# Softmax sums of the last chunk taken straight from the exponentials in a gated cross-attention block

## The chip, the cores and the metric

The kernel runs on all 8 cores of one Trainium2 chip, one batch element on each. The time is that of the slowest core, in device microseconds; the number to predict is the median over runs of the changed kernel.

## The reference, cut to what matters

```python
# per batch element: x [224, 512], context [750, 512], 16 heads of 32
q, c = layer_norm(layernorm(x)), layer_norm(context)
Q, K, V = q @ Wq + bq, c @ Wk + bk, c @ Wv + bv
attn = softmax(Q @ K.T * 32**-0.5)          # per head, [224, 750]
x = x + tanh(g_xattn) * ((attn @ V) @ Wo + bo)
W1, W2 = ternary(W1), ternary(W2)           # round(W / mean|W|), clipped to -1..1
h = relu(layernorm(x) @ W1.T + b1)          # [224, 2048]
x = x + tanh(g_ffn) * (h @ W2.T + b2)
```

The softmax needs, for each head and query, the exponentials times V, and the sum of the exponentials over the 750 keys, by which the first is divided.

## The kernel before, in words

Every engine has a list of steps written out by hand (SP_STEPS, PE_STEPS, ACT_STEPS, DVE_STEPS, POOL_STEPS); an engine does its own list in that order, and semaphores hold a step until what it needs is done. A step has a kind and a number, as fold.39.

The 16 heads are worked on in four chunks of four heads. The 750 keys of a chunk are taken in three parts of 250 (two tiles of 125), so there are twelve groups, pv.0 to pv.11, three to a chunk; pv.9, pv.10 and pv.11 are the last chunk. Each group goes through these steps:

- expo.4g to expo.4g+3 on TensorE (L692): the logits of one head, keys by queries, two products into one of three banks of ps_exp. The step waits until the exponential three steps earlier has left its bank (exp_done).
- expo.4g to expo.4g+3 on ScalarE (L862): the exponentials, to a ring of eight slots called probs, which lies in the tile work. Each slot holds two key tiles, 125 x 448 in float32. A slot is written again only when the group two back has been used: the first exponential of a group waits for pv_done.
- fold.i on VectorE or GpSimd (L372): adds the two key tiles of slot i, into a ring of eight slots called folds, which lies in the tile wk_parts.
- acc.i on VectorE or GpSimd (L382): adds fold i to the fold (or accumulation) four earlier, that is, the same head's in the group before.
- pv.g on TensorE: eight products of V with the exponentials (L711; two key tiles, four heads, each head in a column strip of 32), and then the sums: products of a block of ones with the folds (L729), four for a group. If the next group's folds are to be added on (adds_up), the group has no sums of its own: they come with the next group. If the group's slots are not folded at all (is_folded is false), the sums are eight products of ones with the exponentials themselves (L722). Every product is float32, and the trace has two records for each. At the end of a group pv_done is raised.

So before, groups 9 and 10 are added together: pv.9 has no sums, pv.10 has four, from acc.40 to acc.43, and pv.11 has four, from fold.44 to fold.47.

When a chunk's three groups are done, take.2c and take.2c+1 on VectorE (two halves of the queries) compute the reciprocal of the sums (L1003) and the product with it (L1005). o.i on ScalarE (L870) and o_lo.i on VectorE (L1010) split the result into two float16 parts, and op0.c and op1.c on TensorE project it. TensorE's pv.9 waits for take.4 and take.5, as all chunks share the bank ps_pv.

Then op.0 on VectorE (L1028) adds the projection to the residual. It waits for op0.3 and for xb.0 on GpSimd (L1110), the add of the gated bias (L1107). On GpSimd's list xb.0 stands behind fold.38, 36, 37, 40, 44 and two clips of ternary weights (L406). After op.0 one thing follows another: statistics, power, normalization, transposes (L764), their split (L886), and the feed-forward part: two layers on TensorE (L777, L556), each for two halves of the queries. The code before the change:

## Time and profile before

| | |
|---|---|
| median of 3 runs | 146.4 us (145.97 to 150.54) |
| the profiled execution | 147.51 us, span of its slowest core 145.7 us |
| TensorE busy | 125.7 us, 86% of the span |
| VectorE busy | 112.3 us, 77% |
| ScalarE busy | 97.1 us, 67% |
| GpSimd busy | 49.6 us, 34% |
| chain that ended last, by engine | TensorE 47%, VectorE 20%, ScalarE 12%, issue 7%, DMA 6%, GpSimd 4% |

Times in the rows count from the start of the span of core 2, the slowest. A busy share is an average over stages that different engines limit; the chain that ended last says which one limits where. PE is TensorE's products, DVE is VectorE, ACT ScalarE, POOL GpSimd. Products are pipelined and their ends are modelled, so the start of the next product is the better measure of how long a set of products holds TensorE.

### The profile page before, as it was taken

How to read it: one execution, taken by the hardware profiler on the slowest of the kernel's cores; microseconds unless marked ns; L12 is line 12 of the kernel's file. 1: busy time of each engine (PE TensorE's matmuls, PEld its weight loads, DVE VectorE, ACT ScalarE, POOL GpSimd, SP SyncE). 2: the span in 40 equal slices, each digit the busy share in tenths (PEclk: the TensorE clock that was granted, in tenths of full speed). 3: DMA queues.
4: the chain of work that ended last, by engine and by line, in shares of the span. 5: the costliest groups of instructions: out<-in, count | busy, mean ns of one | idle time of the engine just before them, and what ended most of it. 6: DMA issues, size and time to landing. Idle time of an engine off the chain costs nothing.

```text
span 145.7 us, 3369 instructions; the slowest of 8 cores (142.8 to 145.7 us)
## 1 busy us (share of the span) xinstructions
PE 125.7 (86%) x1274; PEld 93.4 (64%) x1274; DVE 112.3 (77%) x260; ACT 97.1 (67%) x192; POOL 49.6 (34%) x69
## 2 busy tenths in 40 slices
PE   4924987879999698999999899997868799999992
PEld 4924964549644276756875566654424599999991
DVE  2338697997989967799989999999958985945411
ACT  3004999878856508999997999898998467650000
POOL 3013522118830007902091547007097567000000
PEclk9998799999999959999999999999999999999999
DMA  4899999999998799100597000200000100001111
GB/s 91 159 248 284 380 279 291 270 407 305 286 221 201 233 277 297 43 0 0 126 305 178 9 0 0 63 4 2 0 0 15 53 7 0 4 0 32 36 32 32
DMA packets 5704, 18.82 MB, mean 129 GB/s; under 512 B 1246, under 2 KB 2142, under 8 KB 4664
## 3 DMA queue, kind: packets, MB, share of 16 engines
q1 hardware_dynamic: 5304, 17.46, 42.2%
q0 software_dynamic: 384, 1.15, 3.3%
q8 instruction: 10, 0.16, 0.4%
q14 instruction: 6, 0.05, 0.1%
HBM read 15.06 MB, written 0.46 MB: 107 GB/s over the span
## 4 chain that ended last, share of the span: by engine, by line
PE 47%; DVE 20%; ACT 12%; issue 7%; DMA 6%; POOL 4%; SPq 2%; DVEq 0%; ACTq 0%; POOLq 0%
PE ps_fill L556 29%; PE ps_fill L777 9%; DMA work<-ctx_in 6%; PE ps_score L664 5%; ACT work L862 4%; DVE row_max L983 3%; DVE wk_parts L372 2%; DVE o_norm L1003 2%; ACT x_normed L880 2%; DVE stats L935 2%; DVE wk_parts L382 2%; PE ps_pv L711 2%; PE ps_exp L692 2%; SPq L505 1%; POOL w_ternary L406 1%
## 5 line engine op out<-in xcount | busy, mean ns | idle before, releaser
L983 DVE TENSOR_REDUCE row_max<-ps_score 112x2 f32<-112x750 f32 x32 | 29.9, 935 | 5.0 <-PE ps_score L664 4.9
L862 ACT ACTIVATE work<-ps_exp 125x448 f32<-125x448 f32 x48 | 23.2, 547 | 2.3 <-PE ps_exp L692 1.0
L556 PE MATMUL ps_fill<-wv_parts,ctx_t 128*125 128x256 f16 x144 | 19.4, 288 | 0.0
L556 PE MATMUL ps_fill<-ctx_t,wk_parts 128*128 128x375 f16 x96 | 17.2, 323 | 1.8 <-DVE wk_parts L467 1.2
L556 PEld LDWEIGHTS ps_fill<-wv_parts,ctx_t 128*125 128x125 f16 x144 | 16.6, 143 | 1.7 <-issue 1.7
L372 POOL TENSOR_TENSOR wk_parts<-work 125x224 f32<-125x224 f32 x16 | 11.5, 740 | 17.8 <-DVE wk_parts L382 17.0
L880 ACT ACTIVATE x_normed<-w_raw 128x1024 f32<-128x1024 f32 x16 | 16.9, 1056 | 0.1
L391 ACT ACTIVATE w_raw<-w_raw,inverse_scale 128x1024 int32<-128x1024 f32 x15 | 16.9, 1156 | 0.0
L692 PE MATMUL ps_exp<-q_stack,k_stack 100*128 100x224 f16 x96 | 14.3, 262 | 0.9 <-ACT work L862 0.7
L556 PE MATMUL ps_fill<-w_raw,work 128*112 128x256 f16 x128 | 14.1, 273 | 0.0
L664 PE MATMUL ps_score<-k_stage,q_stage 32*112 32x375 f16 x64 | 11.9, 368 | 2.5 <-DVE row_max L983 2.3
L556 PEld LDWEIGHTS ps_fill<-w_raw,work 128*112 128x112 f16 x128 | 13.9, 130 | 0.0
L556 PEld LDWEIGHTS ps_fill<-ctx_t,wk_parts 128*128 128x128 f16 x96 | 8.6, 97 | 8.0 <-issue 2.5
L777 PE MATMUL ps_fill<-x_t,w_ternary 128*128 128x112 f16 x256 | 12.9, 213 | 0.7 <-ACT x_t L886 0.7
L777 PEld LDWEIGHTS ps_fill<-x_t,w_ternary 128*128 128x128 f16 x256 | 12.7, 98 | 0.9 <-issue 0.9
L711 PE MATMUL ps_pv<-work,values 125*32 125x224 f32 x192 | 11.6, 358 | 1.0 <-DVE o_norm L1005 0.9
L692 PEld LDWEIGHTS ps_exp<-q_stack,k_stack 100*128 100x128 f16 x96 | 7.7, 106 | 6.3 <-ACT work L862 3.0
L589 PE MATMUL ps_fill<-ident 128*128 128x128 f16 x120 | 9.8, 262 | 2.0 <-POOL ident L1070 2.0
L894 ACT ACTIVATE k_stack<-ps_fill,b_cols 128x112 f32<-128x112 f32 x32 | 8.7, 355 | 4.2 <-PE ps_fill L777 4.2
L372 DVE TENSOR_TENSOR wk_parts<-work 125x224 f32<-125x224 f32 x32 | 11.4, 382 | 0.0
L589 PEld LDWEIGHTS ps_fill<-ident 128*128 128x128 f16 x120 | 9.7, 123 | 2.1 <-POOL ident L1065 2.0
L664 PEld LDWEIGHTS ps_score<-k_stage,q_stage 32*112 32x112 f16 x64 | 4.0, 122 | 10.6 <-DVE row_max L983 7.5
(124 smaller groups left out, 207.5 us busy)
## 6 DMA issues: line engine op xcount, KB each, us to landing
w_raw<-w1t SPq DMA_DIRECT2D x4, 1024.0 KB, 20.3
w_raw<-w2t SPq DMA_DIRECT2D x4, 1024.0 KB, 9.6
k_stack<-k_stage POOLq DMA_DIRECT2D x12, 93.8 KB, 7.8
k_stack<-k_stage SPq DMA_DIRECT2D x12, 93.8 KB, 4.6
w_raw<-w_k SPq DMA_DIRECT2D x2, 512.0 KB, 11.7
w_raw<-w_q SPq DMA_DIRECT2D x2, 512.0 KB, 13.1
w_raw<-w_v SPq DMA_DIRECT2D x2, 512.0 KB, 17.7
w_raw<-w_o SPq DMA_DIRECT2D x2, 512.0 KB, 15.3
```

The lines of the kernel that those rows point to most:

```text
L372: on.tensor_tensor(folds[:, i % PROBS, :], probs[:, i % PROBS, 0:NQ], probs[:, i % PROBS, NQ:2 * NQ], ALU.add).then_inc(step_done["fold", ...
L391: done = on.activation(frm.bitcast(I32), frm, ACT.Copy, scale=scale)
L556: done = pe.matmul(out_ap, left(a, c), right(b, c), start=first and n == 0, stop=last and n == total - 1)
L589: pe.matmul(ps_fill[:, 1, 0:P] if i < 2 else ps_exp[:, 2, 0:P], ident16[:, :], ident16[:, :], start=True, stop=True)
L664: pe.matmul(ps_score[0:HQ, b, 0:KH], q_stage[rows, 0, c, tile(t)], k_stage[rows, 0, c, half(s)], start=True, stop=True, tile_position=(HD ...
L692: last = pe.matmul(ps_exp[0:rows, i % 3, t % 2 * NQ:(t % 2 + 1) * NQ], k_stack[0:STACK_ROWS, h, t * KR:t * KR + rows], q_stack[0:STACK_ROW ...
L711: last = pe.matmul(ps_pv[HD * j:HD * (j + 1), 0:NQ], values[:, 2 * u + k, c * P + j * HD:c * P + (j + 1) * HD], probs[:, (HC * i + j) % PR ...
L777: last = pe.matmul(bank[:, j * HQ:(j + 1) * HQ], w1q[:, k, chunk(4 * g + j)], x_t[:, part, k, tile(t)], start=not part and not j and not k ...
L862: on.activation(probs[:, i % PROBS, :], ps_exp[0:KR, i % 3, 0:2 * NQ], ACT.Exp, scale=EXP_SCALE).then_inc(exp_done, 1)
L880: on.activation(x_z_flat[:, :], piece_of(w1_raw if i < 8 else w2_raw, i), ACT.Abs, accum_out=abs_sum[:, i:i + 1]).then_inc(piece_summed, 1)
L894: last = on.activation(f1_lift[:, i % RING, j * HQ:(j + 1) * HQ], bank[:, j * HQ:(j + 1) * HQ], ACT.Relu, bias=b1_col[:, c:c + 1])
L983: on.tensor_reduce(row_max[:, c, t, s, 2 * pair:2 * pair + 2], ps_score[0:HQ, :, 0:KH], AX.X, ALU.max) \
```

## The change

Folds 40 to 47 and accumulations 40 to 43 leave the lists. With no accumulation 40, pv.9 takes its own four sums from folds 36 to 39; with no folds 40 to 47, pv.10 and pv.11 take eight sums each straight from the exponentials. The reciprocal of a take becomes a step of its own, recip.i, and the take that is left waits for pv_done too. A constant EARLY is added, which lets the first scores use another bank; it is 0, and then scores, maxima and their waits are as before.

```diff
 DVE_STEPS
-    o_lo.3 thr.1 take.4 take.5 fold.42 fold.43 fold.39 o_lo.4 fold.41 acc.43 acc.41 o_lo.5 acc.42 fold.45 acc.40
-    fold.46 fold.47 take.6 o_lo.6 take.7 op.0 st2.0 o_lo.7 refine2.0 norm2.0 clip.7 op.1 yt_lo.0 st2.1 clip.8
+    fold.34 acc.33 acc.34 o_lo.2 o_lo.3 thr.1 recip.4 take.4 recip.5 take.5 fold.39 o_lo.4 o_lo.5 recip.6 take.6
+    o_lo.6 recip.7 take.7 op.0 st2.0 o_lo.7 refine2.0 norm2.0 clip.7 op.1 yt_lo.0 st2.1 clip.8 refine2.1 f1_hi.0
 POOL_STEPS
-    fold.14 fold.21 clip.3 acc.19 acc.22 fold.24 clip.2 fold.28 fold.26 fold.38 fold.36 fold.37 fold.40 fold.44 clip.5
-    clip.6 xb.0 xb.1 pow2.0 x2b.0 pow2.1 clip.14 x2b.1 clip.10
+    fold.14 fold.21 clip.3 acc.19 acc.22 fold.24 clip.2 fold.28 fold.26 fold.38 fold.36 fold.37 clip.5 clip.6 xb.0
+    xb.1 pow2.0 x2b.0 pow2.1 clip.14 x2b.1 clip.10
...
+EARLY = 0
...
+        def score_banks(i):
+            return ps_exp if i < EARLY and i % 2 else ps_score
+
+        def before_score(i):
+
+            return i - 2 if i < EARLY or i == EARLY and i % 2 == 0 else i - 1
...
-                    if i:
-
-                        pe.wait_ge(max_taken, i)
+                    if before_score(i) >= 0:
+                        pe.wait_ge(max_taken, before_score(i) + 1)
...
-                elif kind == "take":
-
+                elif kind == "recip":
                     c, t = i // 2, i % 2
                     dve.wait_ge(pv_done, 3 * c + 3)
                     if c >= 2:
-
                         dve.wait_ge(o_split, i - 3)
                     on.reciprocal(o_norm[:, c % 2, tile(t)], ps_pv[:, NQ + t * HQ:NQ + (t + 1) * HQ]).then_inc(o_recip, 1)
+                elif kind == "take":
+                    c, t = i // 2, i % 2
+                    dve.wait_ge(pv_done, 3 * c + 3)
                     dve.wait_ge(o_recip, i + 1)
```

TensorE, from pv.9 to the first projection of the last chunks, before (ps_exp are logits, values the PV products, ones the sums, wk_parts the folds):

```order
L711 MATMUL ps_pv<-work,values 32x224 [waits exp_done,o_taken]
L711 MATMUL ps_pv<-work,values 32x224 x7
L692 MATMUL ps_exp<-q_stack,k_stack 128x224 [waits exp_done]
...
L711 MATMUL ps_pv<-work,values 32x224 [waits exp_done]
L711 MATMUL ps_pv<-work,values 32x224 x7
L729 MATMUL ps_pv<-wk_parts,ones 32x224 [waits acc_by_dve]
L729 MATMUL ps_pv<-wk_parts,ones 32x224 x3
L711 MATMUL ps_pv<-work,values 32x224 [waits exp_done]
L711 MATMUL ps_pv<-work,values 32x224 x7
L729 MATMUL ps_pv<-wk_parts,ones 32x224 [waits fold_by_pool,fold_by_dve]
L729 MATMUL ps_pv<-wk_parts,ones 32x224 x3
```

and now:

```order
L722 MATMUL ps_pv<-work,values 32x224 [waits exp_done,o_taken]
L722 MATMUL ps_pv<-work,values 32x224 x7
L741 MATMUL ps_pv<-wk_parts,ones 32x224 [waits fold_by_pool,fold_by_dve]
L741 MATMUL ps_pv<-wk_parts,ones 32x224 x3
L703 MATMUL ps_exp<-q_stack,k_stack 128x224 [waits exp_done]
...
L722 MATMUL ps_pv<-work,values 32x224 [waits exp_done]
L722 MATMUL ps_pv<-work,values 32x224 x7
L734 MATMUL ps_pv<-work,ones 32x224 x8
L722 MATMUL ps_pv<-work,values 32x224 [waits exp_done]
L722 MATMUL ps_pv<-work,values 32x224 x7
L734 MATMUL ps_pv<-work,ones 32x224 x8
```

Four sums now stand behind pv.9, ahead of the last three logits; the sums of pv.10 and pv.11 are eight products instead of four and wait for no fold.

VectorE, from take.5 to op.0, before (L372 are folds, L382 accumulations, L1010 o_lo):

```order
L1005 TENSOR_TENSOR o_norm<-ps_pv,o_norm 128x112 [waits o_recip]
L372 TENSOR_TENSOR wk_parts<-work 125x224 [waits exp_done,pv_done] x2
L372 TENSOR_TENSOR wk_parts<-work 125x224 [waits exp_done,acc_by_dve]
L1010 SCALAR_TENSOR_TENSOR o_t<-o_norm,bv_cols,o_t 128x112 [waits o_hi]
L372 TENSOR_TENSOR wk_parts<-work 125x224 [waits exp_done,pv_done]
L382 TENSOR_TENSOR wk_parts<-wk_parts 125x224 [waits fold_by_dve]
...
L372 TENSOR_TENSOR wk_parts<-work 125x224 [waits exp_done,acc_by_dve] x2
L1003 RECIPROCAL o_norm<-ps_pv 128x112 [waits o_split,pv_done]
```

and now:

```order
L1018 TENSOR_TENSOR o_norm<-ps_pv,o_norm 128x112 [waits o_recip,pv_done]
L381 TENSOR_TENSOR wk_parts<-work 125x224 [waits exp_done,acc_by_dve]
L1023 SCALAR_TENSOR_TENSOR o_t<-o_norm,bv_cols,o_t 128x112 [waits o_hi] x2
L1013 RECIPROCAL o_norm<-ps_pv 128x112 [waits o_split,pv_done]
L1018 TENSOR_TENSOR o_norm<-ps_pv,o_norm 128x112 [waits o_recip,pv_done]
```

Of the folds fold.39 is left; reciprocal and product stand in the same order as they did, and the product waits for pv_done too.

GpSimd, from its last folds to xb.0, before:

```order
L372 TENSOR_TENSOR wk_parts<-work 125x224 [waits exp_done,acc_by_dve] x3
L372 TENSOR_TENSOR wk_parts<-work 125x224 [waits exp_done,pv_done]
L372 TENSOR_TENSOR wk_parts<-work 125x224 [waits exp_done,acc_by_dve]
L406 TENSOR_SCALAR w1_ternary<-w1_raw 128x1024 [waits round_by_act] x2
L1107 TENSOR_SCALAR q_stage<-q_stage,gates 112x512 [waits tanh_ready,bo_loaded]
```

and now:

```order
L381 TENSOR_TENSOR wk_parts<-work 125x224 [waits exp_done,acc_by_dve] x3
L415 TENSOR_SCALAR w1_ternary<-w1_raw 128x1024 [waits round_by_act] x2
L1120 TENSOR_SCALAR q_stage<-q_stage,gates 112x512 [waits tanh_ready,bo_loaded]
```

The clips and the gated bias stand directly behind fold.37; the two folds between them, one of which waited for an accumulation on VectorE, are gone.

## Rows read from the trace of the kernel before

**Rows 1.** The head of the profile page.

```profile
span 145.7 us, 3369 instructions; the slowest of 8 cores (142.8 to 145.7 us)
```

**Rows 2.** Chain that ended last, core 2, from 108 us: start, length, what.

```profile
108.40 0.68 POOL q_stage L1107
...
121.05 7.87 PE ps_fill L777 x160
128.91 13.99 PE ps_fill L556 x128
```

**Rows 3.** TensorE's timeline: start, length, line, records, [idle before <-releaser].

```profile
102.11 0.96 PE L711 MATMUL ps_pv<-work,values 125*32 125x224 f32 x16 [0.86 <-DVE o_norm L1005]
103.01 0.56 PE L692 MATMUL ps_exp<-q_stack,k_stack 100*128 100x224 f16 x4
103.79 0.36 PE L692 MATMUL ps_exp<-q_stack,k_stack 100*128 100x224 f16 x2 [0.22 <-ACT work L862]
104.09 0.96 PE L711 MATMUL ps_pv<-work,values 125*32 125x224 f32 x16
105.32 0.59 PE L729 MATMUL ps_pv<-wk_parts,ones 125*32 125x224 f32 x8 [0.27 <-DVE wk_parts L382]
105.72 0.94 PE L711 MATMUL ps_pv<-work,values 125*32 125x224 f32 x16
106.54 0.59 PE L729 MATMUL ps_pv<-wk_parts,ones 125*32 125x224 f32 x8
107.05 0.85 PE L556 MATMUL ps_score<-wqo_parts,o_t 128*112 128x512 f16 x3
109.25 2.80 PE L556 MATMUL ps_score<-wqo_parts,o_t 128*112 128x512 f16 x12 [1.35 <-DVE o_t L1010]
```

**Rows 4.** VectorE's timeline: takes 2, 3 and 5, folds, takes 6 and 7, op.0.

```profile
90.22 0.28 DVE L1005 TENSOR_TENSOR o_norm<-ps_pv,o_norm 128x112 f32<-128x112 f32 x1
90.41 0.85 DVE L1003 RECIPROCAL o_norm<-ps_pv 128x112 f32<-128x112 f32 x1
...
100.71 0.27 DVE L1005 TENSOR_TENSOR o_norm<-ps_pv,o_norm 128x112 f32<-128x112 f32 x1
100.90 0.85 DVE L1003 RECIPROCAL o_norm<-ps_pv 128x112 f32<-128x112 f32 x1
...
101.97 0.98 DVE L372 TENSOR_TENSOR wk_parts<-work 125x224 f32<-125x224 f32 x3
...
107.18 0.86 DVE L1003 RECIPROCAL o_norm<-ps_pv 128x112 f32<-128x112 f32 x1 [1.31 <-PE ps_pv L729]
...
110.00 0.27 DVE L1005 TENSOR_TENSOR o_norm<-ps_pv,o_norm 128x112 f32<-128x112 f32 x1
110.55 0.69 DVE L1028 SCALAR_TENSOR_TENSOR x_residual<-ps_score,x_residual 112x512 f32<-112x512 f32 x1 [0.27 <-POOL x_residual L1110]
```

**Rows 5.** ScalarE's timeline: o.5, then expo.44 to expo.47.

```profile
102.88 0.40 ACT L870 ACTIVATE o_t<-o_norm,bv_cols 128x112 f16<-128x112 f32 x1
103.19 1.85 ACT L862 ACTIVATE work<-ps_exp 125x448 f32<-125x448 f32 x4
```

**Rows 6.** GpSimd's timeline: folds, clips, adds of the bias.

```profile
98.83 2.56 POOL L372 TENSOR_TENSOR wk_parts<-work 125x224 f32<-125x224 f32 x4 [7.49 <-DVE wk_parts L382]
105.34 1.05 POOL L372 TENSOR_TENSOR wk_parts<-work 125x224 f32<-125x224 f32 x1 [3.95 <-DVE wk_parts L382]
106.37 2.04 POOL L406 TENSOR_SCALAR w_ternary<-w_raw 128x1024 f16<-128x1024 int32 x2
...
109.16 2.52 POOL L1110 TENSOR_TENSOR x_residual<-q_stage,x_residual 112x512 f32<-112x512 f32 x2
```

**Rows 7.** Stretches: us, busy by engine (last row: TensorE alone), PEclk, DMA share, GB/s.

```profile
50.00:52.00 2.00, 1.44 (x8) 1.27 (x9) 2.00 (x4) 0.79 (x2) 0.00 (x0) 0.72 1.01 250
52.00:54.00 2.00, 2.00 (x10) 1.44 (x8) 0.83 (x3) 0.00 (x0) 0.00 (x0) 0.50 0.94 277
...
108.00:110.00 2.00, 0.74 (x4) 1.00 0.00 0
```

More of the change, by code:

```diff
@@ L96 @@
     fold.5 max.15 w_lo.14 max.16 top.1 acc.4 max.17 fold.7 fold.6 max.18 fold.8 acc.6 max.19 w_lo.15 fold.10 max.20
-    fold.11 acc.8 acc.11 max.21 acc.5 acc.10 fold.9 fold.12 max.22 take.0 max.23 take.1 top.2 max.24 fold.13 fold.17
-    max.25 acc.17 fold.16 max.26 clip.0 max.27 fold.18 acc.16 fold.19 acc.18 max.28 fold.22 acc.21 max.29 fold.20
-    fold.23 o_lo.0 acc.20 acc.23 max.30 take.2 take.3 acc.28 max.31 fold.27 fold.31 fold.25 o_lo.1 top.3 fold.29
-    acc.31 acc.29 fold.30 tot.1 fold.33 clip.1 fold.32 fold.35 acc.30 acc.32 acc.35 fold.34 acc.33 acc.34 o_lo.2
-    o_lo.3 thr.1 take.4 take.5 fold.42 fold.43 fold.39 o_lo.4 fold.41 acc.43 acc.41 o_lo.5 acc.42 fold.45 acc.40
-    fold.46 fold.47 take.6 o_lo.6 take.7 op.0 st2.0 o_lo.7 refine2.0 norm2.0 clip.7 op.1 yt_lo.0 st2.1 clip.8
-    refine2.1 f1_hi.0 norm2.1 clip.9 yt_lo.1 f1_hi.1 f1_hi.2 f1_lo.0 f1_lo.1 clip.13 clip.11 clip.12 f1_hi.3 f1_lo.2
-    clip.15 f1_hi.4 f1_lo.3 f1_lo.4 f2.0 f1_hi.5 f1_hi.6 f1_hi.7 f1_lo.5 f2.1 f1_lo.6 f1_lo.7 f2.2 f2.3
+    fold.11 acc.8 acc.11 max.21 acc.5 acc.10 fold.9 fold.12 max.22 recip.0 take.0 max.23 recip.1 take.1 top.2 max.24
+    fold.13 fold.17 max.25 acc.17 fold.16 max.26 clip.0 max.27 fold.18 acc.16 fold.19 acc.18 max.28 fold.22 acc.21
+    max.29 fold.20 fold.23 o_lo.0 acc.20 acc.23 max.30 recip.2 take.2 recip.3 take.3 acc.28 max.31 fold.27 fold.31
+    fold.25 o_lo.1 top.3 fold.29 acc.31 acc.29 fold.30 tot.1 fold.33 clip.1 fold.32 fold.35 acc.30 acc.32 acc.35
+    fold.34 acc.33 acc.34 o_lo.2 o_lo.3 thr.1 recip.4 take.4 recip.5 take.5 fold.39 o_lo.4 o_lo.5 recip.6 take.6
+    o_lo.6 recip.7 take.7 op.0 st2.0 o_lo.7 refine2.0 norm2.0 clip.7 op.1 yt_lo.0 st2.1 clip.8 refine2.1 f1_hi.0
+    norm2.1 clip.9 yt_lo.1 f1_hi.1 f1_hi.2 f1_lo.0 f1_lo.1 clip.13 clip.11 clip.12 f1_hi.3 f1_lo.2 clip.15 f1_hi.4
+    f1_lo.3 f1_lo.4 f2.0 f1_hi.5 f1_hi.6 f1_hi.7 f1_lo.5 f2.1 f1_lo.6 f1_lo.7 f2.2 f2.3
 """
@@ L663, in _ @@
                         rows = slice(HD * j, HD * (j + 1))
-                        pe.matmul(ps_score[0:HQ, b, 0:KH], q_stage[rows, 0, c, tile(t)], k_stage[rows, 0, c, half(s)],
+                        pe.matmul(score_banks(i)[0:HQ, b, 0:KH], q_stage[rows, 0, c, tile(t)], k_stage[rows, 0, c, half(s)],
                                   start=True, stop=True, tile_position=(HD * j, 0)).then_inc(score_ready, 1)
@@ L686, in _ @@
                         pe.wait_ge(shift_rows, c + 1)
+                    if i < 3 and EARLY > 1:
+                        pe.wait_ge(max_taken, (EARLY - 2) // 2 * 2 + 2)
                     if i >= 3:
@@ L713, in _ @@
                                              probs[:, (HC * i + j) % PROBS, k * NQ:(k + 1) * NQ],
-                                             start=u == 0 and k == 0, stop=False, tile_position=(0, HD * j))
+                                             start=u == 0 and k == 0, stop=False,
+                                             tile_position=(0, HD * j))
                     if i + 1 < DC * TH and adds_up(HC * (i + 1)):
@@ L982, in _ @@
                     dve.wait_ge(score_ready, 2 * i + 2)
-                    on.tensor_reduce(row_max[:, c, t, s, 2 * pair:2 * pair + 2], ps_score[0:HQ, :, 0:KH], AX.X, ALU.max) \
+                    on.tensor_reduce(row_max[:, c, t, s, 2 * pair:2 * pair + 2], score_banks(i)[0:HQ, 0:2, 0:KH], AX.X, ALU.max) \
                         .then_inc(max_taken, 1)
```

## The prediction

> **What bounds the kernel now.** First the head of the profile [rows 1]: the cores' spans run from 142.8 to 145.7 us, and the slowest, core 2, is the one whose trace is read below. The profiled execution took 147.51 us, so 1.81 us lie around that span; it is 1.11 us over the median of 146.4. Every change below is a difference inside this execution, and I add it to the median at the end.
>
> Then the chain of waits from the end backwards [rows 2]. From 121.05 us TensorE works without a hole through the two layers of the feed-forward part (160 products in 7.87 us, then 128 in 13.99 us), so whatever starts the first layer later ends the kernel later by as much. In front of it the chain runs through GpSimd: after a fold and two clips [rows 6] the gated bias (L1107, 108.40) and the add of the bias to the residual (L1110), which releases VectorE's L1028, step op.0 [rows 4]. From there to the first layer one thing follows another. So the stretch that decides is the last chunk of the attention, 102 to 110.6 us, and the order on four engines is to be read there.
>
> TensorE in that stretch [rows 3]: PV products of group 9 at 102.11, the logits of expo.45 and 46 at 103.01, expo.47 at 103.79 after 0.22 us of idleness, PV of group 10 at 104.09, its four sums at 105.32 after 0.27 us of idleness for an accumulation on VectorE, PV of group 11 at 105.72, its four sums at 106.54, the output projection at 107.05. VectorE [rows 4] begins the reciprocal of take.6 at 107.18, after waiting 1.31 us for TensorE, and take.7 ends at 110.00 + 0.27 = 110.27; op.0 starts at 110.55, held 0.27 us more by GpSimd. ScalarE does o.5 and then the last four exponentials at 103.19 [rows 5]. So two strands end at op.0: TensorE's sums, reciprocals and splits, ready at 110.27, and GpSimd's, ready at 110.55. The second wins by about 0.27 us.
>
> **What the change does there, part by part.**
>
> *Folds and accumulations gone.* Six folds and four accumulations leave VectorE, all between take.5 and take.6, where VectorE waits 1.31 us for TensorE anyway: nothing by themselves. What stays there is fold.39, now right behind take.5: it starts at about 101.97 instead of third in a row of three that takes 0.98 us, so it is done at about 102.3 [rows 4]. GpSimd loses fold.40 and fold.44. The latter stood in front of its clips and waited 3.95 us for VectorE [rows 6]. GpSimd's four folds begin at 98.83 and take 2.56 us; without the fourth, clip.5 can follow at about 100.8, and the two clips (2.04 us), the bias (0.68) and the two adds (2.52) end near 106.1 instead of 111.7 [rows 2, 6]. So GpSimd's strand reaches op.0 some five microseconds early: the 0.27 us goes. What is late next is take.7, so no more than that is won. The products of op0.3 start at 109.25 and three such take 0.85 us, 110.10, which is just before it too [rows 3].
>
> *Sums of group 9.* Nothing adds its folds on any more, so four sum products from folds 36 to 39 stand behind its PV. Fold.39 is there 0.6 us before they are due at 102.93. A PV set followed by sums holds TensorE for 106.54 − 105.72 = 0.82 us, four sums followed by something else for 107.05 − 106.54 = 0.51 us; together 1.33 us against the 103.01 − 102.11 = 0.90 us of now: **+0.43 us**. Behind them the semaphore pv_done is raised, for which expo.44 on ScalarE waits, and expo.47 on TensorE waits for expo.44. So the 0.78 us from expo.45 to expo.47 stay as they are and everything moves by 0.43. At the low end the 0.22 us of idleness ahead of expo.47 takes half of it, since ScalarE ends o.5 at 103.28, only now free for expo.44 [rows 5].
>
> *Sums of group 10.* The trace of before has no set of eight sums straight from the exponentials. The nearest row is the PV set itself: eight products, the same moving operands in the same order, the same four column strips of 32, float32 on both sides: 0.82 us. The ends: twice the shortest four sums (105.32 to 105.72, 0.40 us), 0.80; twice the longest (0.51), 1.02. I take 0.82, since it is the same shape and count. Now group 10 takes 105.72 − 104.09 = 1.63 us, of which 0.41 is the wait for acc.40 to 43 and the hole around it; then 0.82 + 0.82 = 1.64: **+0.01 us**. The wait that goes pays for the four added products.
>
> *Sums of group 11.* No wait stood there, so nothing pays: now 107.05 − 105.72 = 1.33 us, then 0.82 + 0.82 + 0.08 (a PV set before something else took 0.90, not 0.82) = 1.72: **+0.39 us**. Its PV set needs expo.47, which ScalarE would end at 103.19 + 1.85 + 0.43 = 105.47, while TensorE arrives at 106.15: no wait.
>
> *Reciprocals as steps of their own.* In VectorE's order each recip stands directly ahead of its take, as the two instructions did; the only new thing is that the multiplication waits for pv_done as well, which its reciprocal has already seen. A reciprocal that waited for one semaphore started 0.19 us behind the multiplication ahead of it (90.22 to 90.41), and one that waited for two the same 0.19 (100.71 to 100.90) [rows 4]: I take zero. The Trainium skill, Perfetto Trace Analysis, section "Identifying Dependency Chains", says that an instruction that waits on several engines may get extra semaphore instructions put ahead of it; by that the sum would grow, and the pair of rows speaks against it.
>
> **Sum.** TensorE's strand: 0.43 + 0.01 + 0.39 = +0.83 us, so the reciprocal of take.6 moves from 107.18 to 108.01 and take.7 ends at 111.10. GpSimd's 0.27 us goes. op.0 starts at about 111.11 instead of 110.55: **+0.56 us**, and the rest follows unchanged. That is 148.07 us against 147.51 in this execution, and 146.4 + 0.56 = **147.0 us** against the median. Bounds: low 0.43 − 0.22 − 0.01 + 0.29 (0.82 + 0.80 − 1.33) − 0.27 = +0.2; high 0.51 + 0.21 + 0.51 − 0.27 = +1.0. Both of one sign, but far below the 2% (2.9 us) that a measurement of this kernel can tell from no change.
>
> **Rivals.**
>
> *The added sums cost nothing, 145.9 us.* If the sums of a group ran in the shadow of its PV set, the holes would be won and nothing paid: −0.27 (hole ahead of group 10's sums) − 0.27 (GpSimd) = −0.54 us. For it: TensorE has several holes here. Against it: the one set of sums that stands here without a wait, group 11's, holds TensorE for 0.51 us behind its PV set [rows 3]. Chance 0.08.
>
> *Slower by the clock, 148.5 us.* Place: TensorE's thin stretch between the last sums and the first layer, busy 0.74 of 2.00 us at 108 to 110, with the granted clock at 1.00 all the same [rows 7]. Earlier on this core, where TensorE was busy 1.44 of 2.00 us, the clock was 0.72 from 50 to 52 and then 0.50 from 52 to 54 (1.2 of 2.4 GHz): 0.56 + 1.00 = 1.56 us of full-speed time lost. The same fall inside the first layer, which is bound by TensorE, would add that to the 0.56: +2.12 us. It decides if the granted clock is under 1.00 anywhere between 108 and 129 us. Against it: the holes keep their length, and ahead of them TensorE is busier. Chance 0.06.
>
> *The second wait is not free, 147.8 us.* Takes 4 to 7 lie on the strand. If each paid a whole slot of 0.19 us, +0.76 on top, 1.32 us in all. By the page cited above this is what would happen; by the rows it should not. Chance 0.07.
>
> *The change does not do what it says.* The order of instructions shows the sums moved and the folds gone, so only the moves on GpSimd could fail, if its clips were held by something else: then the 0.27 stays hidden in the wait and op.0 moves by the same 0.56, as TensorE's strand is the later one. Chance 0.02, same time.
>
> **How the numbers follow.** The forecast holds 0.77, at 147.0. Runs of before lie between 145.97 and 147.51 without anything odd; with +0.2 to +1.0 this gives 146.2 to 148.5. The range of 146.0 to 148.4 takes most of that and the second-wait case, and leaves out the free sums and the clock. Faster by over 2%: 0.02, for which no case here is large enough. Slower by over 2%: 0.03, a fall of the clock longer than the one seen, or one on top of the high bounds. Within 2%: 0.95.
>
> **What the new profile would show.** Right: 16 records of sums straight from the exponentials in the two last groups, each set some 0.8 us; four sums behind PV of group 9, and expo.44 some 1.5 us after that PV's start instead of 1.1; no idleness ahead of group 10's sums; the reciprocal of take.6 some 5.9 us after PV of group 9 starts (now 5.07); GpSimd's clips directly behind its folds, and op.0 released by VectorE's own work or by TensorE, not by GpSimd. Wrong: a set of eight sums that takes 0.4 us; take.6 no later than now; multiplications that start later behind their reciprocals; a clock under 1.00 after 108 us; a shift of the end unlike the shift of op.0.

## The result, and the profile after

The changed kernel took **150.29 us** (median of four runs, 148.8 to 153.03) beside 146.98 us for the kernel before in the same comparison; the ratio is 1.0176, with a 95% interval of 1.0109 to 1.0242. Forecast were 147.0 us and 146.0 to 148.4. The ratio is of the runs of 148.8 and 149.53 us alone, as those of 151.05 and 153.03 us count as slow (one core at a lower clock), while the median of 150.29 holds all four. In these four runs the median core took 144.25 to 144.55 us, and the slowest lay 2.75 to 6.65 us above it; in the profiled run of the kernel before the median core took 143.55 us and the slowest lay 2.15 us above. Two things have to be found, then: what the change costs, and whether it explains 1.8%.

The profiled run took 148.8 us. Head and clock line of its page, to be held against [rows 1]:

```profile
span 147.0 us, 3401 instructions; the slowest of 8 cores (143.5 to 147.0 us)
...
PEclk9995699999999959999999999999999999999999
```

From the view of cores, after:

```profile
core 0: 144.4 us, clock 0.975
...
core 4: 147.0 us, clock 0.965
```

The slowest core is 2.6 us longer than core 0 with the same program, and its clock was below nine tenths only in the 4th, 5th and 15th of the 40 slices, that is before 56 us. The rest of this section is core 4. TensorE's timeline, after (columns as in [rows 3]):

```profile
103.03 0.96 PE L722 MATMUL ps_pv<-work,values 125*32 125x224 f32 x16 [1.14 <-DVE o_norm L1018]
103.87 0.59 PE L741 MATMUL ps_pv<-wk_parts,ones 125*32 125x224 f32 x8
104.39 0.56 PE L703 MATMUL ps_exp<-q_stack,k_stack 100*128 100x224 f16 x4
105.17 0.37 PE L703 MATMUL ps_exp<-q_stack,k_stack 100*128 100x224 f16 x2 [0.22 <-ACT work L874]
105.47 0.96 PE L722 MATMUL ps_pv<-work,values 125*32 125x224 f32 x16
106.25 0.94 PE L734 MATMUL ps_pv<-work,ones 125*32 125x224 f32 x16
107.00 0.94 PE L722 MATMUL ps_pv<-work,values 125*32 125x224 f32 x16
107.76 0.94 PE L734 MATMUL ps_pv<-work,ones 125*32 125x224 f32 x16
108.63 0.85 PE L565 MATMUL ps_score<-wqo_parts,o_t 128*112 128x512 f16 x3
```

From PV of group 9 to that of group 10 it is now 105.47 − 103.03 = 2.44 us (was 1.98 in [rows 3]), from there to group 11 1.53 (1.63), and from PV of group 11 to the reciprocal of take.6 1.77 (1.46). A set of eight sums holds TensorE for 107.00 − 106.25 = 0.75 us. VectorE, after, against [rows 4]:

```profile
100.60 0.86 DVE L1013 RECIPROCAL o_norm<-ps_pv 128x112 f32<-128x112 f32 x1
101.56 0.28 DVE L1018 TENSOR_TENSOR o_norm<-ps_pv,o_norm 128x112 f32<-128x112 f32 x1
101.75 0.85 DVE L1013 RECIPROCAL o_norm<-ps_pv 128x112 f32<-128x112 f32 x1
102.70 0.27 DVE L1018 TENSOR_TENSOR o_norm<-ps_pv,o_norm 128x112 f32<-128x112 f32 x1
102.90 0.92 DVE L381 TENSOR_TENSOR wk_parts<-work 125x224 f32<-125x224 f32 x1
...
108.77 0.86 DVE L1013 RECIPROCAL o_norm<-ps_pv 128x112 f32<-128x112 f32 x1 [4.03 <-PE ps_pv L734]
...
110.46 0.33 DVE L1023 SCALAR_TENSOR_TENSOR o_t<-o_norm,bv_cols,o_t 128x112 f16<-128x112 f32 x1 [0.46 <-ACT o_t L882]
...
111.66 0.28 DVE L1018 TENSOR_TENSOR o_norm<-ps_pv,o_norm 128x112 f32<-128x112 f32 x1
111.86 0.68 DVE L1041 SCALAR_TENSOR_TENSOR x_residual<-ps_score,x_residual 112x512 f32<-112x512 f32 x1
```

op.0 (L1041) follows take.7 at once: GpSimd no longer holds it. But two readings were not forecast. From a reciprocal's start to its product's it is 0.96 and 0.95 us; and fold.39 (L381) takes 0.92 us, where three such took 0.98 together in [rows 4]. ScalarE's last four exponentials wait for the sums that now stand behind PV of group 9, as forecast:

```profile
104.57 1.85 ACT L874 ACTIVATE work<-ps_exp 125x448 f32<-125x448 f32 x4 [0.56 <-PE ps_pv L741]
```

GpSimd, after, against [rows 6]:

```profile
99.60 1.96 POOL L381 TENSOR_TENSOR wk_parts<-work 125x224 f32<-125x224 f32 x3 [7.61 <-DVE wk_parts L391]
101.53 2.04 POOL L415 TENSOR_SCALAR w_ternary<-w_raw 128x1024 f16<-128x1024 int32 x2
103.55 0.83 POOL L1120 TENSOR_SCALAR q_stage<-q_stage,gates 112x512 f32<-112x512 f32 x1
104.46 2.66 POOL L1123 TENSOR_TENSOR x_residual<-q_stage,x_residual 112x512 f32<-112x512 f32 x2
```

The clips stand directly behind the folds, as forecast, and now run beside fold.39.

**What is the change's own.** The same stretches, each from the start of one instruction to the start of the next, read on all eight cores of both profiled runs, agree from core to core within about 0.04 us:

| us | before | after | difference |
|---|---|---|---|
| first logits (expo.0 on TensorE) to reciprocal of take.4 | 43.70 | 43.98 | +0.28 |
| reciprocal of take.4 to PV of group 9 | 2.29 | 2.43 | +0.14 |
| PV of group 9 to reciprocal of take.6 | 5.07 | 5.72 | +0.65 |
| reciprocal of take.6 to that of take.7 | 1.94 | 1.94 | 0.00 |
| reciprocal of take.7 to op.0 | 1.42 | 1.15 | −0.27 |
| op.0 to the first layer | 5.22 | 5.21 | 0.00 |

The last five rows sum to +0.53 with rounding, and with the first row the change costs every core **+0.81 us**, 0.55%. The profiled runs differ by 1.3 us in the slowest core's span. Both slowest cores had a fall of the clock around 50 to 55 us, and both took 43.3 us from the first transposes of the context to the first logits; core 4 of after began its first transposes of the context at 13.34 us, core 2 of before at 12.83, that is 0.51 later. 0.51 + 0.28 + 0.53 = 1.32: the whole difference.

**What is the slowest core's.** Core 0 and core 4 of the same run of after, first transposes of the context and the first products of V, TensorE's timeline. Core 0:

```profile
12.28 2.22 PE L612 MATMUL ps_exp<-ident,work 125*128 125x125 f32 x9 [3.58 <-ACT work L825]
...
50.34 1.52 PE L565 MATMUL ps_fill<-wv_parts,ctx_t 128*125 128x256 f16 x12
```

Core 4:

```profile
13.34 2.22 PE L612 MATMUL ps_exp<-ident,work 125*128 125x125 f32 x9 [4.78 <-ACT work L825]
...
51.40 2.69 PE L565 MATMUL ps_fill<-wv_parts,ctx_t 128*125 128x256 f16 x12
```

And core 4's stretches, with the columns of [rows 7]:

```profile
52.00:54.00 2.00, 2.00 (x10) 1.69 (x8) 1.38 (x4) 0.00 (x0) 0.00 (x0) 0.50 0.85 158
```

Core 4 starts 1.06 us late. From there to the first logits it loses another 1.53 us (43.28 beside 41.75), 1.17 of them in the one set of products shown, at a granted clock of 0.50 (1.2 GHz), where core 0 kept 1.00. Together that is the 2.6 us. The change does not touch an instruction there.

### The profile page after: what moved, and what is told of

It reads as the page before. It is cut to its first block, busy times and chain, and to the rows that moved or that the text cites. A ratio compares the mean times of both kernels' runs of the same rounds, so it can differ in the third digit from the quotient of the medians.

```text
span 147.0 us, 3401 instructions; the slowest of 8 cores (143.5 to 147.0 us)
## 1 busy us (share of the span) xinstructions
PE 127.1 (86%) x1298; PEld 94.6 (64%) x1298; DVE 110.3 (75%) x250; ACT 97.2 (66%) x192; POOL 49.7 (34%) x67
## 3 DMA queue, kind: packets, MB, share of 16 engines
q0 software_dynamic: 384, 1.15, 2.9%
## 4 chain that ended last, share of the span: by engine, by line
PE 49%; DVE 19%; ACT 16%; issue 6%; DMA 5%; SPq 1%; POOL 1%; DVEq 0%; ACTq 0%; POOLq 0%
PE ps_fill L565 28%; PE ps_fill L789 9%; DMA work<-ctx_in 5%; DVE o_norm L1013 5%; PE ps_score L672 4%; DVE row_max L995 3%; ACT values L841 3%; ACT work L874 3%; PE ps_pv L722 3%; DVE wk_parts L381 3%; DVE wk_parts L391 2%; PE ps_exp L703 2%; ACT x_normed L892 1%; ACT ctx_t L321 1%; ACT wk_parts L462 1%
## 5 line engine op out<-in xcount | busy, mean ns | idle before, releaser
L381 POOL TENSOR_TENSOR wk_parts<-work 125x224 f32<-125x224 f32 x14 | 9.8, 724 | 14.3 <-DVE wk_parts L391 13.4
L1013 DVE RECIPROCAL o_norm<-ps_pv 128x112 f32<-128x112 f32 x8 | 6.8, 852 | 4.7 <-PE ps_pv L734 4.0
## 6 DMA issues: line engine op xcount, KB each, us to landing
w_raw<-w_o SPq DMA_DIRECT2D x2, 512.0 KB, 15.1
```

The lines of the kernel that those rows point to most:

```text
L381: on.tensor_tensor(folds[:, i % PROBS, :], probs[:, i % PROBS, 0:NQ], probs[:, i % PROBS, NQ:2 * NQ], ALU.add).then_inc(step_done["fold", ...
L1013: on.reciprocal(o_norm[:, c % 2, tile(t)], ps_pv[:, NQ + t * HQ:NQ + (t + 1) * HQ]).then_inc(o_recip, 1)
```

## The experiments

**Is 1.8% the change's?** The kernel before and the changed kernel, each unaltered, five rounds, and the changed kernel once more later on another chip.

> The kernel before, unchanged, against itself: what the comparison makes of no change. Theory A (the change costs some 0.5 us in its strands at the end plus 0.07 us for each of the takes that lie on the path, about 0.8 us; what was measured beyond that comes from the slowest core's first 60 us, where not one instruction differs): the ratio lies within 0.99 to 1.01, but the slowest core's span lies 1 to 3 us above the median of the cores, and by another amount from run to run. Theory B (the whole 1.8% is the change's): the ratio is 1.00 within 0.3%, and the slowest core's excess over the median of the cores is the same in all runs.

Measured: 0.9986 [0.9922, 1.0051]. In its six runs the slowest core lay 0.4 to 4.15 us above the median core.

> The changed kernel again, unchanged. Theory A: the median core's span is 0.5 to 0.9 us over that of the kernel before, the ratio of times 1.003 to 1.010. Theory B: ratio 1.015 to 1.02 again, with the median core only 0.7 us longer and the slowest core longer by some 2 us in every run. The prediction as it stood: ratio 1.004.

Measured: 1.0052 [0.9962, 1.0143], with the same segments as in the table but for the first of them on core 0, the slowest: there it is 1.4 us longer, at a granted clock of 0.50 from 58 to 60 us.

> The changed kernel once more, unchanged, to settle how much of the first comparison's 1.8% is the change's. Theory: its own instructions cost 0.81 us on every core (0.28 from the logits of group 0 to the reciprocal of take 4, 0.53 from there to op.0), ratio 1.003 to 1.009, and the slowest core's excess over the median of the cores is drawn anew in each run, for this kernel as for the one before. Rival (the change also makes the slowest core slower): ratio 1.013 to 1.02, and an excess of 2 us or more in most runs.

Measured: 1.001 [0.9964, 1.0055]. So the 1.8% does not repeat, and both intervals hold 1.0055, the second only at its end. A measure that the slowest core does not rule, the mean over runs of the median core's span, gives 143.97 and 143.90 us for the kernel before and 144.54 and 144.57 for the changed one: +0.6 us, near the +0.81 of the segments (the unaltered kernel moved 0.2 by this measure, to 144.17).

One sign of the rival was there, all the same: in eight of the twelve runs the slowest core lay 3.4 to 5.45 us above the median core, and their median is 150.57 us. Of the 22 runs of the kernel before beside them, eight had an excess of 2 us or more. Over all comparisons it is 15 of 22 runs of the changed kernel and 32 of 67 of the kernel before. In the two such runs of the changed kernel that have a trace, the excess arises before take.0, the first step that differs; the other thirteen have none. Whether the change makes such a core more frequent stays open.

**Does the second wait cost?** Taken out of the changed kernel, and put into the kernel before, by the one line:

```diff
                 elif kind == "take":
                     c, t = i // 2, i % 2
-                    dve.wait_ge(pv_done, 3 * c + 3)
                     dve.wait_ge(o_recip, i + 1)
```

> The changed kernel without the second wait of the multiplications. Theory A: from a reciprocal's start to that of its multiplication 0.88 us again instead of 0.95, from the reciprocal of take 4 to PV of group 9 2.29 us instead of 2.43, and the median core's span 0.2 to 0.5 us under that of the changed kernel, 0.3 to 0.6 over the kernel before. That the second wait costs nothing: no difference to the changed kernel over 0.1 us.

VectorE's timeline, the changed kernel without the second wait, core 0:

```profile
97.55 0.85 DVE L1013 RECIPROCAL o_norm<-ps_pv 128x112 f32<-128x112 f32 x1
98.44 0.27 DVE L1017 TENSOR_TENSOR o_norm<-ps_pv,o_norm 128x112 f32<-128x112 f32 x1
...
99.70 1.05 DVE L381 TENSOR_TENSOR wk_parts<-work 125x224 f32<-125x224 f32 x1
```

> The kernel before with the second wait put on its multiplications, and nothing else. Theory A: 0.95 us from a reciprocal to its multiplication, takes 0 to 5 move PV of group 9 by 0.2 to 0.4 us, the median core's span 0.2 to 0.5 us over the kernel before, ratio 1.001 to 1.004. That the second wait costs nothing: ratio 1.000, spans equal within 0.1 us.

VectorE's timeline, the kernel before with the second wait, core 0:

```profile
97.69 0.85 DVE L1003 RECIPROCAL o_norm<-ps_pv 128x112 f32<-128x112 f32 x1
98.65 0.27 DVE L1006 TENSOR_TENSOR o_norm<-ps_pv,o_norm 128x112 f32<-128x112 f32 x1
```

Reciprocal to product: 0.89 without, 0.96 with; on all cores 0.88 and 0.95. The wait costs **0.07 us a take** in both kernels and leaves with the line: the first four takes are the +0.28 of the table (43.70 without it), takes 4 and 5 the +0.14 (2.29). The traces show what is added: a semaphore instruction of 0.02 us between the reciprocal and the product, which waits for the reciprocal. The page of the changed kernel counts eight instructions less without the line (3393 for 3401), and that of the kernel before eight more with it (3377 for 3369), one a take. From the reciprocal of take.4 to op.0 the two kernels need 11.11 and 10.87 us (11.25 after, 10.72 before), so there only 0.14 and 0.15 of four takes' 0.28 show. In the changed kernel fold.39 takes up the rest, as the next experiment tells. In the kernel before take.7's part falls into the wait for GpSimd (0.19 us ahead of op.0 instead of 0.27), and o_lo.6 takes 0.33 us instead of 0.40. The ratios, 0.9974 [0.9871, 1.0078] and 1.0049 [0.9985, 1.0113], are too wide to see it; the segments see it on sixteen cores, and the mean median core agrees: 144.11 us without the wait (144.54 with it), 144.26 with it in the kernel before (143.97).

**What does fold.39 beside the clips cost?** Without the second wait fold.39 took 1.05 us instead of 0.92 and the sums of group 9 came 0.97 us after their PV set instead of 0.84. It began earlier beside GpSimd's second clip and ended at the same distance from it: 0.25 us behind the clip's end in both kernels (100.75 and 100.50 us; 103.82 and 103.57). So, on top of the previous edit, fold.39 went to GpSimd, behind fold.37:

```diff
 DVE_STEPS
-    fold.34 acc.33 acc.34 o_lo.2 o_lo.3 thr.1 recip.4 take.4 recip.5 take.5 fold.39 o_lo.4 o_lo.5 recip.6 take.6
+    fold.34 acc.33 acc.34 o_lo.2 o_lo.3 thr.1 recip.4 take.4 recip.5 take.5 o_lo.4 o_lo.5 recip.6 take.6
 POOL_STEPS
-    fold.14 fold.21 clip.3 acc.19 acc.22 fold.24 clip.2 fold.28 fold.26 fold.38 fold.36 fold.37 clip.5 clip.6 xb.0
+    fold.14 fold.21 clip.3 acc.19 acc.22 fold.24 clip.2 fold.28 fold.26 fold.38 fold.36 fold.37 fold.39 clip.5 clip.6 xb.0
```

> The changed kernel without the second wait, and with fold 39 on GpSimd behind fold 37 instead of on VectorE. Theory (fold 39 on VectorE runs beside GpSimd's clip, takes 1.05 us instead of 0.38 and holds the sums of group 9): from PV of group 9 to the reciprocal of take 6 5.72 us instead of 5.87, from the reciprocal of take 4 to op.0 10.96 instead of 11.11. Rival (the 0.14 us are TensorE's own, between the two kinds of product): 5.87 and 11.11 as without it.

Measured: PV of group 9 to the reciprocal of take.6 5.65 us instead of 5.87, take.4 to op.0 10.90 instead of 11.11; one run, 146.83 us. The late fold cost 0.22 us there. In the changed kernel it is 5.72 − 5.65 = 0.07, if nothing else in this stretch depends on the second wait; fold.39 was not moved with that wait in place.

**Sums of the last group alone.** In the kernel before, folds 44 to 47 were left out, so that only group 11 takes eight sums:

```diff
 DVE_STEPS
-    o_lo.3 thr.1 take.4 take.5 fold.42 fold.43 fold.39 o_lo.4 fold.41 acc.43 acc.41 o_lo.5 acc.42 fold.45 acc.40
-    fold.46 fold.47 take.6 o_lo.6 take.7 op.0 st2.0 o_lo.7 refine2.0 norm2.0 clip.7 op.1 yt_lo.0 st2.1 clip.8
+    o_lo.3 thr.1 take.4 take.5 fold.42 fold.43 fold.39 o_lo.4 fold.41 acc.43 acc.41 o_lo.5 acc.42 acc.40
+    take.6 o_lo.6 take.7 op.0 st2.0 o_lo.7 refine2.0 norm2.0 clip.7 op.1 yt_lo.0 st2.1 clip.8
 POOL_STEPS
-    fold.14 fold.21 clip.3 acc.19 acc.22 fold.24 clip.2 fold.28 fold.26 fold.38 fold.36 fold.37 fold.40 fold.44 clip.5
+    fold.14 fold.21 clip.3 acc.19 acc.22 fold.24 clip.2 fold.28 fold.26 fold.38 fold.36 fold.37 fold.40 clip.5
```

> The kernel before with one part of the change: the sums of group 11 straight from the exponentials, folds 44 to 47 gone, all else as before (accumulations 40 to 43 and their sums at group 10 stay). By the terms as measured: group 11 to the reciprocal of take 6 1.76 us instead of 1.46; group 10 to group 11 1.3 instead of 1.63, since accumulation 40 ends 0.3 us earlier without fold 45 in front of it; GpSimd no longer last at op.0, 1.14 instead of 1.42 from the reciprocal of take 7; from the reciprocal of take 4 to op.0 10.4 instead of 10.72. By the terms as predicted: +0.39 and -0.27 and no word on the hole, 10.84, or 10.4 with the hole closed. If the added products cost nothing: 10.1.

Measured: 15.1 to 15.8 us from the reciprocal of take.4 to op.0, 151.33 us: a miss by five microseconds. VectorE keeps its accumulations here, and they came late. Whether the eight sums have a part in it, the next kernel tells: it keeps every product and fold of the kernel before and only moves fold.44 to VectorE, behind acc.40:

```diff
 DVE_STEPS
-    fold.46 fold.47 take.6 o_lo.6 take.7 op.0 st2.0 o_lo.7 refine2.0 norm2.0 clip.7 op.1 yt_lo.0 st2.1 clip.8
+    fold.44 fold.46 fold.47 take.6 o_lo.6 take.7 op.0 st2.0 o_lo.7 refine2.0 norm2.0 clip.7 op.1 yt_lo.0 st2.1 clip.8
 POOL_STEPS
-    fold.14 fold.21 clip.3 acc.19 acc.22 fold.24 clip.2 fold.28 fold.26 fold.38 fold.36 fold.37 fold.40 fold.44 clip.5
+    fold.14 fold.21 clip.3 acc.19 acc.22 fold.24 clip.2 fold.28 fold.26 fold.38 fold.36 fold.37 fold.40 clip.5
```

> The kernel before with fold 44 moved from GpSimd to VectorE, behind accumulation 40, and nothing else: GpSimd's clips and adds no longer wait for VectorE. If GpSimd alone held op.0 by 0.27 us: from the reciprocal of take 7 to op.0 1.15 us instead of 1.42, all stretches before as they were, from the reciprocal of take 4 to op.0 10.45 instead of 10.72. If VectorE's added fold comes too late for group 11's sums: up to 0.3 us more from PV of group 9 to the reciprocal of take 6, and nothing won.

Measured: 15.2 to 16.0 us, 151.34 us, again a miss. So it is not the sums straight from the exponentials, which this kernel does not have. VectorE's timeline of that kernel, core 3:

```profile
99.70 2.10 DVE L372 TENSOR_TENSOR wk_parts<-work 125x224 f32<-125x224 f32 x3
...
102.62 2.85 DVE L382 TENSOR_TENSOR wk_parts<-wk_parts 125x224 f32<-125x224 f32 x2
```

GpSimd's:

```profile
99.08 2.17 POOL L406 TENSOR_SCALAR w_ternary<-w_raw 128x1024 f16<-128x1024 int32 x2
101.24 1.04 POOL L1107 TENSOR_SCALAR q_stage<-q_stage,gates 112x512 f32<-112x512 f32 x1
102.36 2.86 POOL L1110 TENSOR_TENSOR x_residual<-q_stage,x_residual 112x512 f32<-112x512 f32 x2
```

TensorE's:

```profile
102.57 0.37 PE L692 MATMUL ps_exp<-q_stack,k_stack 100*128 100x224 f16 x2 [1.28 <-ACT work L862]
...
106.68 0.97 PE L729 MATMUL ps_pv<-wk_parts,ones 125*32 125x224 f32 x8 [2.84 <-DVE wk_parts L382]
107.43 1.72 PE L711 MATMUL ps_pv<-work,values 125*32 125x224 f32 x16
```

And the stretches:

```profile
104.00:106.00 2.00, 0.00 (x0) 0.00 (x0) 2.00 (x5) 2.00 (x3) 1.22 (x1) 0.84 0.00 0
106.00:108.00 2.00, 1.32 (x16) 0.78 (x20) 1.62 (x6) 0.93 (x1) 0.00 (x0) 0.50 0.36 62
```

Three folds took 2.10 us instead of 0.98 beside the clips, two accumulations 2.85 beside the adds of the bias. TensorE stood idle for 1.28 us ahead of the last logits, whose exponentials had waited for the folds (0.22 in [rows 3]), and for 2.84 us ahead of group 10's sums (0.27). Its granted clock fell to 0.50, and the products behind ran at that level: 0.97 us for four sums (0.59 in [rows 3]). Fold.44 on GpSimd, with its wait of 3.95 us [rows 6], had kept the clips and adds away from VectorE's folds. If that is so, a wait alone must undo it. The same kernel, with GpSimd's clip.5 held until VectorE's fold.47:

```diff
+                    if i == 5:
+                        after(pool, "fold", 47)
                     clip_piece(pool, on, "pool", i)
```

> The run with fold 44 on VectorE, with one wait more: GpSimd's clip 5 waits for VectorE's last fold, fold 47; every instruction is the same. Theory (GpSimd's clips and adds, beside VectorE's folds and accumulations, which read two operands in SBUF, block these): the folds take 0.38 us each again and the first two accumulations 0.69 together instead of 2.85, from PV of group 9 to the reciprocal of take 6 5.07 us instead of 10.1, from the reciprocal of take 4 to op.0 10.5 to 10.75. Rival (the five microseconds come from the order of VectorE's own steps or of TensorE's): 10 us and 15.4 us again.

VectorE's timeline with the wait, core 3:

```profile
99.64 0.99 DVE L372 TENSOR_TENSOR wk_parts<-work 125x224 f32<-125x224 f32 x3
...
101.09 0.69 DVE L382 TENSOR_TENSOR wk_parts<-wk_parts 125x224 f32<-125x224 f32 x2
```

0.99 and 0.69 us, and 10.74 from take.4 to op.0, where the kernel before has 10.72 (147.92 us, one run). The collision is shown: the same instructions, one wait more, five microseconds less. The Trainium skill, SBUF — State Buffer, section "Who interferes with whom", says that a VectorE instruction with two inputs in SBUF contends with a GpSimd instruction that reads SBUF, over ports that they share and that one of them holds exclusively. The traces agree: folds and accumulations, with two such inputs, were lengthened; reciprocals and products that read PSUM were not (0.86 and 0.28 us beside the adds, in the last kernel below).

**Can the sums be had ahead of the last PV?** Group 11's eight sums stand before its PV products, the sums of the last chunk go to another bank, and the reciprocals wait for them alone. First on the kernel without folds 44 to 47:

```diff
+                    if i == DC * TH - 1:
+                        for k in range(2):
+                            for j in range(HC):
+                                last = pe.matmul(last_sums[HD * j:HD * (j + 1), 0:NQ], ones[0:KR, 0:HD],
+                                                 probs[:, (HC * i + j) % PROBS, k * NQ:(k + 1) * NQ], start=False,
+                                                 stop=k == 1, tile_position=(0, HD * j))
+                        last.then_inc(sums_done, 1)
...
-                    dve.wait_ge(pv_done, 3 * c + 3)
+                    if c == DC - 1:
+                        dve.wait_ge(sums_done, 1)
+                    else:
+                        dve.wait_ge(pv_done, 3 * c + 3)
...
+                    if i == 2 * (DC - 1):
+                        dve.wait_ge(pv_done, 3 * c + 3)
```

> A version meant to beat both: accumulations 40 to 43 as before, the sums of group 11 straight from the exponentials, but ahead of its PV products and, like those of group 10, in a bank of ps_fill that lies idle there, so that the reciprocal of take 6 runs beside the PV products; no second wait but at take 6. Theory: from PV of group 9 to that reciprocal 4.2 us instead of 5.07, from the reciprocal of take 6 to that of take 7 1.95 to 2.0, then 1.15 to op.0; from the reciprocal of take 4 to op.0 9.6 to 9.8 instead of 10.72; the median core 0.9 to 1.1 us shorter than before, ratio 0.993. Rival (another wait takes the place, at op.0 or at the first projection): 10.4, ratio 0.998.

Measured: 14.5 to 15.2 us, ratio 1.0261 [1.014, 1.0382]: a miss by the same collision (two accumulations 2.85 us, the clock at 0.50 from 106 us). Then with clip.5 held until acc.40:

```diff
+                    if i == 5:
+                        after(pool, "acc", 40)
                     clip_piece(pool, on, "pool", i)
```

> The version with the sums of group 11 first, with one wait more: GpSimd's clip 5 waits for accumulation 40 on VectorE. Theory (the collision was all that spoiled it): from PV of group 9 to the reciprocal of take 6 4.2 us, from the reciprocal of take 4 to op.0 9.6 to 9.8 instead of 10.72, op.0 released by VectorE or TensorE or just at the end of GpSimd's add; the median core 0.9 to 1.1 us shorter than that of the kernel before, ratio 0.993. Rival (GpSimd, held back, is last at op.0): 10.2 to 10.5.

Measured: 10.42 us, ratio 0.9954 [0.9904, 1.0004]. PV of group 9 to the reciprocal of take.6 is 4.32 (5.07 before), but from there to that of take.7 it is 2.75 instead of 1.94. The 10.42 us lie in the rival's range, but GpSimd is not what holds op.0, which starts 0.19 us behind take.7's product. The reason, core 3, ScalarE's timeline:

```profile
102.89 3.24 ACT L394 ACTIVATE w_raw<-w_raw,inverse_scale 128x1024 int32<-128x1024 f32 x3
106.01 0.40 ACT L877 ACTIVATE o_t<-o_norm,bv_cols 128x112 f16<-128x112 f32 x1
```

VectorE's timeline:

```profile
104.41 0.86 DVE L1014 RECIPROCAL o_norm<-ps_fill 128x112 f32<-128x112 f32 x1 [1.47 <-PE ps_fill L715]
105.37 0.28 DVE L1018 TENSOR_TENSOR o_norm<-ps_pv,o_norm 128x112 f32<-128x112 f32 x1
106.44 0.80 DVE L1023 SCALAR_TENSOR_TENSOR o_t<-o_norm,bv_cols,o_t 128x112 f16<-128x112 f32 x1 [0.79 <-ACT o_t L877]
```

The split o.6 waits for three weight roundings on ScalarE, though take.6 ends at 105.65; and o_lo.6, two inputs in SBUF, takes 0.80 us beside GpSimd's adds. Both were then removed: o.6 ahead of the third rounding, the adds ahead of the clips.

```diff
 ACT_STEPS
-    expo.47 round.14 round.9 round.10 o.6 round.8 o.7 round.12 round.15 yt.0 round.13 f1.0 f1.1 f1.2 yt.1 f1.3 f1.4
+    expo.47 round.14 round.9 o.6 round.10 round.8 o.7 round.12 round.15 yt.0 round.13 f1.0 f1.1 f1.2 yt.1 f1.3 f1.4
 POOL_STEPS
-    fold.14 fold.21 clip.3 acc.19 acc.22 fold.24 clip.2 fold.28 fold.26 fold.38 fold.36 fold.37 fold.40 clip.5
-    clip.6 xb.0 xb.1 pow2.0 x2b.0 pow2.1 clip.14 x2b.1 clip.10
+    fold.14 fold.21 clip.3 acc.19 acc.22 fold.24 clip.2 fold.28 fold.26 fold.38 fold.36 fold.37 fold.40
+    xb.0 xb.1 clip.5 clip.6 pow2.0 x2b.0 pow2.1 clip.14 x2b.1 clip.10
```

The wait for acc.40 moves from clip.5 to the gated bias ahead of xb.0.

> As the version with group 11's sums first and GpSimd held, with two moves: on ScalarE the split of take.6 (o.6) stands ahead of the third of the weight roundings that followed the last exponentials, and on GpSimd the two adds of the gated bias stand ahead of the two clips (the gated bias now carries the wait for accumulation 40). Theory: there, from the reciprocal of take.6 to that of take.7 took 2.75 us instead of the 1.94 of the kernel before for two reasons, each gone here: o.6 began 0.36 us late, behind a rounding, and the following o_lo.6 on VectorE took 0.80 instead of 0.33 us because it ran beside GpSimd's adds. So: 1.95 us between the two reciprocals, o_lo.6 0.33 to 0.40 us, from the reciprocal of take.4 to op.0 2.29 + 4.32 + 1.95 + 1.07 = 9.6 us on every core (10.72 before), and about 1.1 us less than the kernel before, a ratio of 0.991 to 0.994. Rival: the adds are not what made o_lo.6 long (it is the place in the bank that TensorE reads, or the split's own operands); then o_lo.6 stays at 0.8, 2.4 us between the reciprocals, 10.05 us in all, ratio 0.996. Second rival: the adds, moved earlier, now run beside the last accumulations or the reciprocal and lengthen those; then the time from PV of group 9 to the reciprocal of take.6 rises over 4.5 us.

VectorE's timeline of that kernel, core 0:

```profile
103.59 0.86 DVE L1014 RECIPROCAL o_norm<-ps_fill 128x112 f32<-128x112 f32 x1 [1.47 <-PE ps_fill L715]
104.55 0.28 DVE L1018 TENSOR_TENSOR o_norm<-ps_pv,o_norm 128x112 f32<-128x112 f32 x1
105.28 0.37 DVE L1023 SCALAR_TENSOR_TENSOR o_t<-o_norm,bv_cols,o_t 128x112 f16<-128x112 f32 x1 [0.46 <-ACT o_t L877]
105.58 0.84 DVE L1014 RECIPROCAL o_norm<-ps_fill 128x112 f32<-128x112 f32 x1
```

GpSimd's:

```profile
103.00 2.52 POOL L1124 TENSOR_TENSOR x_residual<-q_stage,x_residual 112x512 f32<-112x512 f32 x2
```

Measured: 9.66 us on every core from take.4 to op.0, 1.99 between the reciprocals, o_lo.6 0.37 us; ratio **0.9911** [0.9857, 0.9965], the mean of the median core's span 143.03 us beside 143.69. This kernel is faster than the one before, by under 2%. Its segments are 10.72 − 9.66 = 1.06 us shorter on each core; the ratio's 0.9% of some 147 us, 1.3, agrees within its interval. It was not run beside the changed kernel; against that one's 11.25 us and the 0.28 of takes 0 to 3 its segments are 1.87 us shorter.

## Why the prediction was right and wrong

| step of the prediction | forecast | measured |
|---|---|---|
| sums of group 9 | +0.43 | +0.45, of which 0.07 is the late fold.39 |
| sums of group 10 | +0.01 | −0.10 |
| sums of group 11 | +0.39 | +0.30 |
| GpSimd's strand at op.0 | −0.27 | −0.35 |
| o_lo.6, no longer beside the gated bias | not seen | −0.06 |
| second wait, takes 4 to 7 | 0 | +0.29 |
| sum from take.4 to op.0 | +0.56 | +0.53 |
| second wait, takes 0 to 3 | 0 | +0.28 |
| own cost | +0.56 | +0.81 |

That the sum to op.0, +0.53, comes so near the forecast +0.56 is luck: the 0.29 that was left out makes up for what the other rows had too much.

- *Second wait.* "I take zero" is the step that failed in the mechanism. The rows compared were the wrong ones: from a product to the next reciprocal, which waits for semaphores that were raised long before. The product waits for its own engine's reciprocal, and a further wait ahead of it adds 0.07 us (0.88 to 0.95), not 0 and not the 0.19 of the rival (whose sum, 146.4 + 1.32, makes 147.7 and not 147.8). The pair to read would have been reciprocal to product, but before it shows one wait only, so the price had to be bounded, 0 to 0.19 a take, and takes 0 to 3 counted: +0 to +1.5 us. What the Trainium skill, Perfetto Trace Analysis, section "Identifying Dependency Chains", says of extra semaphore instructions was borne out, by one a take. And the rival counted takes 4 to 7 alone: the first four delayed the end too, by 0.28 us.
- *Sums of group 9.* Right, in the path too: the exponentials start 104.57 − 103.03 = 1.54 us behind that PV set's start (1.5 forecast, 1.08 before) because they wait for the sums, and what stands behind moves with them.
- *Sums of group 10 and 11.* The mechanism was right, the size off: a set of eight products before such another set holds TensorE for 0.75 to 0.78 us, not 0.82, which was a PV set in front of sums from folds, and less than the 0.80 taken for the low end. The four sets from PV of group 10 to the sums of group 11 took 108.63 − 105.47 = 3.16 us instead of 1.64 + 1.72 = 3.36, and that 0.20 is all that these two terms had too much (+0.40 forecast, +0.20 measured).
- *GpSimd's strand.* Right that it lets op.0 go, off by 0.08 us: from the start of take.7's product to op.0 it was 0.55 us [rows 4] and is 0.20, more than the 0.27 of idleness that was counted. And o_lo.6, 0.40 us long before, beside the gated bias of 108.40 [rows 2], is 0.33 now: 0.06 us that no step named. Its line in the kernel before, core 2:

```profile
108.80 0.40 DVE L1010 SCALAR_TENSOR_TENSOR o_t<-o_norm,bv_cols,o_t 128x112 f16<-128x112 f32 x1 [0.46 <-ACT o_t L870]
```

- *Folds and accumulations gone*, "nothing by themselves": right for those removed. But fold.39 was to be done at about 102.3, 0.6 us before its sums; beside the clips that this same change had freed it took 0.92 instead of 0.38 us, and the sums were late by some 0.07. I moved GpSimd's work five microseconds early and did not ask what it would run beside.
- *Slower by the clock*: not here. From 106 to 130 us the granted clock is 1.00 on all cores of the three traces of the changed kernel. The mechanism did show in the kernels with the collision.
- *The range.* The sum's terms fit the profile, and still 150.29 us lies outside. The step that failed is "Runs of before lie between 145.97 and 147.51 without anything odd". It set one of three runs, 150.54 us, aside as odd, and with it the slowest core's excess, the largest term of all: 2.75, 6.65, 4.8 and 3.25 us above the median core in the four runs of the changed kernel, where the change's own cost is 0.81. Such runs are common in the kernel before as well, which reached 152.62 us unaltered, with an excess of 2 us or more in 32 of 67. Which core starts late or loses its clock, before 56 us or from 56 to 64, changes from run to run. That the first comparison gave 1.8% and the next two 0.5% and 0.1% is shown. For the profiled run the excess over 0.81 us is traced above; the other three runs of that comparison have no trace, so why their slowest cores were late stays open.

## What to carry to other kernels

When a change frees an engine early, list what its work will then run beside, and look for two-input work on VectorE beside GpSimd: a wait that looks like waste on GpSimd may be what keeps the two apart. Price an added wait from a pair of rows with the same kind of dependence, and count every instance on the chain, not only those at the end. Leave no run of before out of the spread unless its trace gives a reason that the changed kernel cannot have. On eight cores read an edit of half a per cent in segments between two instructions, core by core, since the slowest core's early delays are larger than the edit.
